# Feed-forward part of a fused attention and mixture-of-experts layer: another order of its matmuls, four inner banks, half tiles of the experts' rows, eight pieces at the end

## The chip, the cores and the metric

The kernel runs on one NeuronCore of a Trainium2 chip, in one launch. The metric is device time in microseconds (us), the median of several executions. The profile shows one further execution of the same program. Its span, from the first instruction to the last, is a little shorter than its device time.

## The reference

The input is 8 sequences of 512 tokens, 4096 tokens of 128 numbers, all in float32. The layer is two residual parts, each with a layer norm ahead of it:

```
x = x + attention(layernorm(x))
x = x + ffn(layernorm(x))
```

The attention (16 heads, 4 of them local, 12 with sorted buckets) takes most of the time and keeps its instructions, but for one `iota`. The feed-forward part is this, with S = 4096, E = 8 experts, capacity 512, 128 -> 512 -> 128 in each expert:

```
a = layer_norm(x, attn_nw, attn_nb)                 # a second norm, its own weights
gates = softmax(a @ wg); idx = argmax(gates)        # one expert a token
locations = running count of earlier tokens of the same expert
keep = locations < capacity
h   = gelu(a[tokens of e] @ inter_w[e] + inter_b[e])
moe = (h @ output_w[e] + output_b[e]) * gate        # back to the tokens' places
res = gelu(a @ res_inter_w + res_inter_b) @ res_output_w + res_output_b
coef = softmax(a @ res_coef)                        # 128 -> 2
out = res * coef[:, 0] + moe * coef[:, 1] + x
```

## The kernel before

The 4096 tokens are 32 tiles of 128 rows; eight residual groups of four tiles (512 tokens) go through the residual MLP, and each expert has 512 slots, so an expert and a group are the same size. `attention_block` handles 8 tiles a turn in four turns. During its turns it also norms and gates the tiles of the turn before, scatters their rows by slot to `disp` in HBM and leaves the transposed normed rows in `at`. So when `feed_forward_block` begins, three quarters of the tokens have been sent to their experts, and the last 8 tiles (`PART`, groups 6 and 7) have not. For those it must still do the two norms (DVE), the transposes and gates (TensorE), the choice and the slots (DVE, with one running count by matmul on TensorE, `G.prefix`), and eight indirect scatters (GpSimd, `disp`). Only when the last scatter has landed does SP load the experts' rows (`xe_all`).

The work of a group or an expert is two steps on TensorE. The inner step (`inner`, L1520) has four chunks `c`, each a float32 matmul of 512 columns (two instructions) into a 512-column bank of `ps_h`; ScalarE applies gelu from there into `h_t` (L1371). There are two such banks, so chunk `c` waits for the gelu of chunk `c - 2` (`h_done`). The outer step (`outer`, L1528) is 16 small products of 128 columns (32 instructions) into one 512-column bank of `ps_o`; VectorE adds the bias from there, and multiplies by the group's coefficient (`add_residual`, L1424 to L1431) or the expert's share (`finish_rows`, L1471 and L1476). The outer step of a group is issued after the inner step of the next one, so that gelu is done by then.

Each engine has an order written out by hand; semaphores tie them. TensorE's order:

```
inner0 inner1 outer0 inner2 outer1 | 8 transposes | inner3 | gates | outer2 | counts |
inner4 outer3 inner5 outer4 | columns(e0) | outer5 | inner(e0) columns(e1) |
three turns of [inner(e odd) columns(next) outer(e even) inner(next) columns(next) outer(e odd)] |
inner(e7) outer(e6) inner6 outer(e7) inner7 outer6 outer7
```

`columns` transposes the rows of an expert into `ps_t` (two banks; L1553), ScalarE applies the second norm's weights from there (`xe_t`, L1400). Gates and counts have a bank each, `ps_g` and `ps_l`. VectorE does the norms, then `add_residual(0)` and `(1)`, then the choice and the slots, then `(2)` and `(3)`; `(4)` and `(5)` stand behind the wait for the first experts' rows. For each expert GpSimd scatters four times 128 finished rows to `moe` in HBM, to the row that the token's number names (L1362). At the end SP waits for all scatters, loads `moe` in four pieces of 8 tiles (L1329), VectorE adds each to the residual sum in `x_sb` (L1510), and SP stores each (L1334). The token in partition p of tile t has number 128 t + p.

Of the kernel before, what the change touches and what calls it, by code (L numbers as in the profile page):

```python
# [304 lines left out]
def attention_block(nc, ctx, x_sb, ident, vecs, w_gate, base_dram, A):  # L305
# [264 lines left out]
    def _(pool):  # L570
        done = [0]

        def link(ins):
# [9 lines left out]
        nc.gpsimd.iota(view(x_sb, 0, P, BLOCK + D, [[ROW, TILES]]).bitcast(I32), pattern=[[P, TILES]], base=0,  # L583
                       channel_multiplier=1)
# [614 lines left out]
def feed_forward_block(nc, ctx, x_sb, ident, vecs, w_gate, base_dram, A, out):  # L1199
# [15 lines left out]
    KNOWN = GRP - 2  # L1215

# [63 lines left out]
    moe_in = [sem(f"moe_in{i}") for i in range(4)]  # L1280
    res_added = sem("res_added")
    BANKS = 2
# [13 lines left out]
    def _(sp):  # L1296
# [30 lines left out]
        for i in range(4):  # L1327
            t = TILES // 4
            sp.dma_start(mg[:, t * i:t * i + t, :],  # L1329
                         moe[t * P * i:t * P * (i + 1), :].rearrange("(t p) d -> p t d", p=P)).then_inc(moe_in[i], 16)  # L1330
        for i in range(4):
            t = TILES // 4
# [3 lines left out]
        sp.wait_ge(stored, 64)  # L1336

    @block.gpsimd
    def _(pool):
# [9 lines left out]
        nc.gpsimd.memset(moe_sb[:, 0:1], 0.0).then_inc(consts_ready, 1)  # L1349
# [17 lines left out]
    def gelu_steps(act, base, i, bias, chunks=range(CH)):  # L1367

        for c in chunks:
            act.wait_ge(h_full, base + (c + 1))  # L1370
            nc.scalar.activation(h_t[i][:, c * 512:c * 512 + 512], ps_h[:, (c % 2) * 512:(c % 2) * 512 + 512], GELU,  # L1371
# [3 lines left out]
    def _(act):  # L1375
        act.sem_inc(h_done, BANKS)

        def res_gelu(g, after=0):
            gelu_steps(act, (after + g) * CH, g % 2, lambda c: cols[:, c_rb1 + c:c_rb1 + c + 1])
# [6 lines left out]
        res_gelu(2)  # L1386
# [21 lines left out]
    def _(dve):  # L1408
# [7 lines left out]
        dve.sem_inc(o_done, BANKS)  # L1416

        def add_residual(g, after=0):
# [4 lines left out]
            dve.wait_ge(o_full, n + 1)  # L1423
            nc.vector.tensor_tensor(rv, ps_o[:, i * 512:i * 512 + 512].rearrange("p (t d) -> p t d", d=D),  # L1424
                                    view(res_b2, 0, P, 0, [[0, 4], [1, D]]), ALU.add).then_inc(o_done, 1)
            dve.wait_ge(o_done, BANKS + n + 1)
# [8 lines left out]

        layer_norm_stats(nc, link, lambda t: x1g[:, t, :], bn, ln_small, PART, 1e-5, var_ready)
# [3 lines left out]
        link(layer_norm_rows(nc, ln_small, y, lambda t: x1g[:, t, :], PART))  # L1440
        layer_norm_stats(nc, link, y, bn, ln_small, PART, 1e-12, var_ready)
# [10 lines left out]
        add_residual(1)  # L1452
# [13 lines left out]
        def finish_rows(turn, i):  # L1466

            ev = eo[i][:, :].rearrange("p (t d) -> p t d", d=D)
            dve.wait_ge(o_full, turn * 2 + (AHEAD + 1 + i))
            be = b2[:, bass.ds(turn * (2 * D) + i * D, D)].unsqueeze(1).to_broadcast([P, 4, D])  # L1470
            nc.vector.tensor_tensor(ev, ps_o[:, i * 512:i * 512 + 512].rearrange("p (t d) -> p t d", d=D),  # L1471
                                    be, ALU.add).then_inc(o_done, 1)
            dve.wait_ge(o_done, turn * 2 + (BANKS + AHEAD + i + 1))
            cols_e = xe_all[:, bass.ds(turn * (2 * CAP // P * ROW) + i * (CAP // P * ROW), CAP // P * ROW)]
            share = cols_e.rearrange("p (j r) -> p j r", r=ROW)[:, :, D + 1:D + 2].to_broadcast([P, CAP // P, D])
# [165 lines left out]
```

## Time and profile before

| | us |
|---|---|
| median of 3 runs (826.18 to 832.87) | 828.43 |
| the profiled execution, device time | 828.24 |
| its span | 826.5 |
| its feed-forward part, from its first instruction at 678.4 to the end | 148.1 |

In the rows below, a chain row is start, length, what was running; in a timeline, start, length, engine, line, operation, output<-input, count, and in brackets the idle time of the engine before it and what ended that. `x8` of the inner step is four chunks. SPq is SP issuing a DMA, not the transfer. The granted clock is a share of TensorE's full clock of 2.4 GHz.

### The profile page before, as it was taken

The page shows a single profiled execution, that of the slowest core. Times are in us where ns is not written, and L with a number is a line of the kernel's source. Part 1 is how long each engine was busy: PE and PEld are TensorE (multiplying, and loading weights), DVE is VectorE, ACT ScalarE, POOL GpSimd, SP SyncE. Part 2 cuts the span into 40 slices and gives each one's busy share as a digit, 9 for nine tenths or more (in the row PEclk, how much of TensorE's full clock was granted, in tenths as well). Part 3 has the DMA queues.
Part 4 walks back from the last instruction along what each step waited for, and adds up shares of the span by engine and source line. Part 5 has one row for each costly group of instructions (what it writes and reads, how often), then busy time and mean ns, then how long its engine had stood idle before and what let it go on. Part 6 is the DMA issues. An engine that isn't in the chain of part 4 may idle for free. (4 is left out here: it accounts for less than half of the span.)

```text
span 826.5 us, 20200 instructions
## 1 busy us (share of the span) xinstructions
PE 736.9 (89%) x7894; PEld 556.6 (67%) x7894; DVE 493.2 (60%) x1310; ACT 399.5 (48%) x680; POOL 122.8 (15%) x169
## 2 busy tenths in 40 slices
PE   0889999997999999879999998899999769979993
PEld 0566777774667767656768776667777765657663
DVE  6167775664777756738776467486855836521224
ACT  0556564644456555345565553564746214524430
POOL 9500101022010010300100103001000130213451
PEclk9989999999999999999999899999999968999997
DMA  8283314330222132302222324022133113032317
GB/s 226 47 244 65 61 30 98 65 67 25 54 53 52 47 83 52 87 6 53 53 52 65 65 52 115 2 60 57 42 88 63 41 47 128 16 128 74 108 48 216
DMA packets 65591, 60.65 MB, mean 73 GB/s; under 512 B 7862, under 2 KB 59740, under 8 KB 65372
## 3 DMA queue, kind: packets, MB, share of 16 engines
q1 hardware_dynamic: 63196, 54.57, 27.3%
q0 software_dynamic: 2304, 4.81, 1.6%
q8 instruction: 65, 1.06, 0.6%
q14 instruction: 26, 0.21, 0.1%
HBM read 15.82 MB, written 13.25 MB: 35 GB/s over the span
## 5 line engine op out<-in xcount | busy, mean ns | idle before, releaser
L1057 PEld LDWEIGHTS ps_o<-p_t,vals 128*64 128x64 f32 (+1 forms) x2048 | 67.1, 140 | 41.7 <-ACT p_t L746 31.7
L1057 PE MATMUL ps_o<-p_t,vals 128*64 128x64 f32 (+1 forms) x2048 | 74.9, 227 | 12.4 <-ACT p_t L746 6.3
L1038 PEld LDWEIGHTS ps_e<-ident,p_wide 128*128 128x128 f32 (+1 forms) x512 | 58.9, 140 | 34.3 <-DVE p_wide L471 22.3
L1131 PE MATMUL work<-xn_cur,w_qkv 128*128 128x512 f32 x160 | 80.3, 619 | 0.8 <-DVE r_exp L809 0.5
L1038 PE MATMUL ps_e<-ident,p_wide 128*128 128x128 f32 (+1 forms) x512 | 69.1, 279 | 11.4 <-DVE p_wide L471 11.2
L746 ACT COPY p_t<-ps_e 128x1024 f32<-128x1024 f32 (+1 forms) x64 | 64.7, 1011 | 29.8 <-PE ps_e L1038 29.4
L723 ACT COPY q_diag<-work 64x512 f32<-64x512 f32 x128 | 74.2, 580 | 8.4 <-PE work L1131 6.9
L1371 ACT ACTIVATE h_t<-ps_h,cols 128x512 f32<-128x512 f32 x64 | 43.9, 687 | 58.1 <-PE ps_h L1520 58.0
L1180 PE MATMUL work<-w_out,att_t 128*128 128x128 f32 x512 | 63.9, 284 | 6.1 <-ACT att_t L753 6.1
L753 ACT COPY att_t<-ps_o 128x512 f32<-128x512 f32 x64 | 37.7, 589 | 64.5 <-PE ps_o L1057 64.4
L672 ACT COPY v_nat<-work 128x512 f32<-128x512 f32 x64 | 37.4, 586 | 60.4 <-PE work L1123 60.3
L1180 PEld LDWEIGHTS work<-w_out,att_t 128*128 128x128 f32 x512 | 60.6, 198 | 7.5 <-ACT q_diag L723 5.8
L1123 PE MATMUL work<-w_qkv,xn_turned 128*128 128x256 f32 x256 | 63.2, 403 | 2.7 <-ACT xn_turned L666 2.7
L1027 PE MATMUL ps_s<-keys,q_diag 128*64 128x64 f32 x1536 | 57.4, 231 | 5.5 <-DVE s_masked L842 5.5
L471 DVE TENSOR_TENSOR p_wide<-probs,mask_sort 128x1024 f32<-128x1024 f32 x48 | 58.8, 1225 | 1.7
L1027 PEld LDWEIGHTS ps_s<-keys,q_diag 128*64 128x64 f32 x1536 | 51.4, 144 | 10.9 <-DVE s_masked L842 6.1
L1123 PEld LDWEIGHTS work<-w_qkv,xn_turned 128*128 128x128 f32 x256 | 50.7, 204 | 10.9 <-issue 3.1
L859 DVE TENSOR_REDUCE stat<-shifted 128x8 f32<-128x128 f32 (+1 forms) x64 | 19.3, 301 | 63.6 <-ACT shifted L740 63.6
L740 ACT ACTIVATE shifted<-shifted 128x128 f32<-128x128 f32 (+1 forms) x64 | 21.0, 328 | 66.4 <-DVE shifted L851 66.2
L1169 PEld LDWEIGHTS work<-r_t,k_nat 128*64 128x64 f32 x768 | 41.2, 137 | 17.2 <-issue 9.1
L1169 PE MATMUL work<-r_t,k_nat 128*64 128x128 f32 x768 | 49.9, 277 | 2.3
L957 DVE COPY keys<-work 128x512 f32<-128x512 f32 x48 | 33.2, 692 | 30.4 <-PE work L1169 29.9
(251 smaller groups left out, 1226.6 us busy)
## 6 DMA issues: line engine op xcount, KB each, us to landing
vals<-v_nat SPq DMA_DIRECT2D x192, 64.0 KB
vals<-v_re SPq DMA_DIRECT2D x192, 64.0 KB
vals<-v_nat SPq DMA_DIRECT2D x48, 80.0 KB
disp<-keys SPq DMA_DIRECT2D x1, 2112.0 KB, 8.9
xe_all<-disp SPq DMA_DIRECT2D x8, 264.0 KB, 4.1
x_sb<-in_x_dram SPq DMA_DIRECT2D x4, 512.0 KB, 7.4
moe<-keys SPq DMA_DIRECT2D x1, 2048.0 KB, 14.8
at<-a_cols SPq DMA_DIRECT2D x4, 512.0 KB, 2.7
```

The costliest lines, as they stand in the source:

```text
L471: return nc.vector.tensor_tensor(p_wide[:, 0:GROUPS * n].rearrange("p (a m b) -> p a m b", m=shape[1], b=shape[2]), view(probs, 0, P, 0, s ...
L723: ins = nc.scalar.copy(view(q_diag, 64 * j, 64, n * 1024 + j * HALF, [[64, 2 * GROUPS], [1, HALF]]), src[64 * j:64 * j + 64, :].rearrange( ...
L746: nc.scalar.copy(p_t[u % 2][0:n, :], ps_e[0:n, :]).then_inc(e_done, 1)
L753: nc.scalar.copy(att_t[:, pp * TOK + b * SEQ:pp * TOK + (b + 1) * SEQ], ps_o[:, :]).then_inc(o_done, 1)
L1027: last = nc.tensor.matmul(ps_s[64 * half:64 * half + 64, g * P:g * P + n], q_diag[:, o:o + 64], moving, start=True, stop=True)
L1038: last = nc.tensor.transpose(ps_e[0:n, g * P:g * P + P], p_wide[:, g * n:g * n + n], ident[:, :])
L1057: last = nc.tensor.matmul(ps_o[64 * j:64 * j + 64, g * 64:g * 64 + 64], vals[c % 2][0:n, o:o + 64], p[:, j], start=True, stop=True)
L1123: last = nc.tensor.matmul(w[:, h * 256:h * 256 + 256], xn_turned[:, (2 * n + h) * P:(2 * n + h) * P + P], w_qkv[:, 2048 + c * 256:2048 + c ...
L1131: nc.tensor.matmul(free_bank(step), w_qkv[:, o:o + P], tokens[:, part * 512:part * 512 + 512], start=True, stop=True).then_inc(work_full, 1)
L1169: last = nc.tensor.matmul(w[64 * j:64 * j + 64, t * P:t * P + P], k_nat[:, o:o + 64], r_t[:, h * P:h * P + P], start=True, stop=True)
L1180: last = nc.tensor.matmul(w[:, t * P:t * P + P], att_t[:, o:o + P], w_out[:, (2 * c + pp) * D:(2 * c + pp) * D + D], start=(pp == 0), stop ...
L1371: nc.scalar.activation(h_t[i][:, c * 512:c * 512 + 512], ps_h[:, (c % 2) * 512:(c % 2) * 512 + 512], GELU, bias=bias(c)).then_inc(h_done, 1)
```

## The change

- TensorE's order at the start: the transposes of the last 8 tiles go between the halves of inner2, the gates right behind inner2, the counts between the halves of inner3; outer1 and outer2 come after the gates and after inner3. ScalarE's order follows (two chunks of group 2, the transposed tiles, the other two, the exponential, then group 3).
- VectorE: the first norm's rows go to `moe_sb` (free until the end) in place of `y_rows`, so that adding them to `x1g` can come after the second norm's rows; `add_residual(1)` moves from before the choice to after the slots.
- `ps_h` has four banks, one for each chunk. Gates and counts use the two banks of `ps_t`.
- An expert's outer step writes two half tiles, one in each bank of `ps_o`, and signals each; VectorE does each half with two operations of 256 columns (four for an expert, two before), and GpSimd scatters two times 128 rows behind each half. The next expert's outer step waits until both halves have been read.
- Order at the end: inner(e7) outer(e6) outer(e7) inner6 inner7 outer6 outer7.
- The last additions are eight pieces of 4 tiles. A token's row in `moe` becomes 32 p + t, so that a load of a piece reads 2 KB for each partition in one run (16 KB from the next partition's), where it read rows of 512 B.

```diff
-        nc.gpsimd.iota(view(x_sb, 0, P, BLOCK + D, [[ROW, TILES]]).bitcast(I32), pattern=[[P, TILES]], base=0,
-                       channel_multiplier=1)
+        nc.gpsimd.iota(view(x_sb, 0, P, BLOCK + D, [[ROW, TILES]]).bitcast(I32), pattern=[[1, TILES]], base=0,
+                       channel_multiplier=TILES)
...
+    H_BANKS = CH
+    O_BANKS = 2
+    PIECES = 8
...
-    ps_h = psum("ps_h", 1024)
-    ps_o = psum("ps_o_b", 1024)
-    ps_g = psum("ps_g", 512)
-    ps_l = psum("ps_l", 512)
+    ps_h = psum("ps_h", H_BANKS * 512)
+    ps_o = psum("ps_o_b", O_BANKS * 512)
+    ps_g, ps_l = ps_t[:, 0:512], ps_t[:, 512:1024]
...
-                sp.wait_ge(o_full, turn * 2 + (AHEAD + 1 + i))
+                sp.wait_ge(o_full, turn * 4 + (2 * AHEAD + 2 + 2 * i))
                 load_w2(turn * 2 + (2 + i), i)
...
+        t = TILES // PIECES
+        for i in range(PIECES):
             sp.dma_start(mg[:, t * i:t * i + t, :],
-                         moe[t * P * i:t * P * (i + 1), :].rearrange("(t p) d -> p t d", p=P)).then_inc(moe_in[i], 16)
+                         moe[0:TILES * P, :].rearrange("(p t) d -> p t d", t=TILES)[:, t * i:t * i + t, :]).then_inc(moe_in[i], 16)
...
-            pool.wait_ge(eo_ready, e + 1)
             for j in range(4):
+                if j % 2 == 0:
+                    pool.wait_ge(eo_ready, 2 * e + j // 2 + 1)
...
-        res_gelu(2)
+        res_gelu(2, chunks=range(2))
         for n in range(2):
...
-        res_gelu(3)
+        res_gelu(2, chunks=range(2, CH))
         act.wait_ge(shift_ready, 1)
         nc.scalar.activation(G.gates[:, :], G.gates[:, :], ACT.Exp).then_inc(exp_ready, 1)
+        res_gelu(3)
...
-        nc.vector.tensor_tensor(x1g, x1g, yr[:, :, 0:D], ALU.add).then_inc(base_ready, 1)
         dve.wait_ge(var_ready, 2)
         layer_norm_scale(nc, link, ln_small, PART)
-        dve.wait_ge(base_ready, 1)
-        layer_norm_rows(nc, ln_small, y, y, PART).then_inc(rows_ready, 1)
+        layer_norm_rows(nc, ln_small, y, first_y, PART).then_inc(rows_ready, 1)
+        nc.vector.tensor_tensor(x1g, x1g, mg[:, 0:PART, :], ALU.add).then_inc(base_ready, 1)
...
         add_residual(0)
-        add_residual(1)
         dve.wait_ge(g_full, 1)
...
+            for half in range(2):
+                ev = eo[i][:, half * 256:half * 256 + 256].rearrange("p (t d) -> p t d", d=D)
+                dve.wait_ge(o_full, turn * 4 + (2 * AHEAD + 2 * i + half + 1))
+                ins = nc.vector.tensor_tensor(ev, ps_o[:, half * 512:half * 512 + 256].rearrange("p (t d) -> p t d", d=D), be, ALU.add)
...
+                nc.vector.tensor_tensor(ev, ev, share, ALU.mult).then_inc(eo_ready, 1)
...
-        def outer(base, passes, i, wb):
-            pe.wait_ge(h_done, base + (BANKS + CH))
-            pe.wait_ge(o_done, passes + 1)
+        def outer(base, emptied, i, wb, columns):
+            pe.wait_ge(h_done, base + (H_BANKS + CH))
+            pe.wait_ge(o_done, emptied + O_BANKS)
...
-            last.then_inc(o_full, 1)
+                if j % 2:
+                    last.then_inc(o_full, 1)
...
         def res_outer(g, after=0):
-            outer((after + g) * CH, after + g, g % 2, res_w2)
+            outer((after + g) * CH, AHEAD + E if after else g - 1, g % 2, res_w2, lambda j: g % 2 * 512 + j * D)
...
-            outer(turn * (2 * CH) + (AHEAD * CH + CH * i), turn * 2 + (AHEAD + i), i, w2[i])
+            outer(turn * (2 * CH) + (AHEAD * CH + CH * i), turn * 2 + (AHEAD + i), i, w2[i], lambda j: j // 2 * 512 + j % 2 * D)
 
         res_inner(0)
         res_inner(1)
         res_outer(0)
-        res_inner(2)
-        res_outer(1)
+        res_inner(2, chunks=range(2))
         pe.wait_ge(rows_ready, 1)
+        pe.wait_ge(vecs_done, 1)
...
-        res_inner(3)
+        res_inner(2, chunks=range(2, CH))
         pe.wait_ge(t_done, 2)
...
-        res_outer(2)
+        res_outer(1)
+        res_inner(3, chunks=range(2))
         pe.wait_ge(chosen_ready, 1)
         G.prefix(ps_l).then_inc(l_full, 1)
+        res_inner(3, chunks=range(2, CH))
+        res_outer(2)
...
         expert_outer(last_turn, 0)
+        expert_outer(last_turn, 1)
         res_inner(AHEAD, E)
-        expert_outer(last_turn, 1)
```

## Rows read from the trace of the kernel before

**Rows 1.** The page's first part: busy time and share of each engine.

```profile
PE 736.9 (89%) x7894; PEld 556.6 (67%) x7894; DVE 493.2 (60%) x1310; ACT 399.5 (48%) x680; POOL 122.8 (15%) x169
```

**Rows 2.** Stretches: length, busy time by engine, granted clock, DMA share, GB/s.

```profile
681.00:685.30 4.30, 3.78 (x4) 1.18 (x4) 3.92 (x22) 1.99 (x3) 0.00 (x0) 0.50 0.88 243
727.00:730.50 3.50, 0.16 (x2) 0.00 (x0) 0.47 (x2) 0.00 (x0) 0.00 (x0) 1.00 0.57 179
730.50:736.40 5.90, 5.88 (x37) 5.89 (x38) 2.28 (x4) 0.78 (x1) 0.00 (x0) 0.71 0.73 260
821.00:825.00 4.00, 0.00 (x0) 0.00 (x0) 0.52 (x1) 0.00 (x0) 0.00 (x0) 0.50 1.14 345
```

**Rows 3.** The chain of waits from the residual groups to the first expert.

```profile
687.79 3.86 PE ps_h L1520 x8
...
703.29 3.66 PE ps_h L1520 x8
706.95 1.69 PE ps_g L1575 x16
...
715.80 1.41 POOL disp L1355
...
725.10 2.28 DMA disp<-y_rows_b,slot_i_b
...
727.40 2.61 DMA xe_all<-disp
...
730.51 1.01 PE ps_t L1553 x4
731.53 4.85 PE ps_o_b L1528 x32
```

**Rows 4.** The chain of waits, one expert of the loop.

```profile
749.73 1.72 PE ps_h L1520 x4
...
751.46 1.99 PE ps_h L1520 x4
753.45 0.44 PE ps_t L1553 x4
753.89 3.57 PE ps_o_b L1528 x32
```

**Rows 5.** The chain of waits at the end.

```profile
797.49 0.96 POOL moe L1362
...
808.48 2.22 DMA moe<-eo,xe_all
...
820.29 1.22 DVE x_sb L1510
```

**Rows 6.** The timeline of TensorE's matmuls.

```profile
685.34 6.31 PE L1520 MATMUL ps_h<-a_t,x_sb 128*128 128x512 f32 x12 [0.41 <-ACT h_t L1371]
...
741.74 3.98 PE L1520 MATMUL ps_h<-xe_t,w 128*128 128x512 f32 x8 [1.18 <-ACT xe_t L1400]
...
806.34 7.31 PE L1528 MATMUL ps_o_b<-x_sb,h_t 128*128 128x128 f32 x64
```

**Rows 7.** The timeline of VectorE.

```profile
688.14 1.22 DVE L1442 TENSOR_TENSOR x_sb<-x_sb,y_rows_b 128x1024 f32<-128x1024 f32 x1
...
691.56 2.14 DVE L86 TENSOR_SCALAR y_rows_b<-y_rows_b,ln_small_b 128x128 f32<-128x128 f32 x8
...
708.68 0.23 DVE L244 TENSOR_REDUCE gate_small_b<-ps_g 128x8 f32<-128x64 f32 x1 [4.08 <-PE ps_g L1575]
...
712.03 0.18 DVE L267 TENSOR_SCALAR chosen_bf_b<-work_b 128x64 bf16<-128x64 f32 x1
...
714.83 0.17 DVE L302 TENSOR_TENSOR y_rows_b<-gate_small_b,gates_b 128x8 f32<-128x8 f32 x1
...
815.14 0.69 DVE L1431 TENSOR_TENSOR x_sb<-x_sb,res 128x512 f32<-128x512 f32 x1
```

**Rows 8.** DMA issues of the feed-forward part: count, KB each, median us to landing.

```profile
w<-in_output_w_dram SPq DMA_DIRECT2D x8, 256.0 KB, 2.9
```

More of the change, by code:

```diff
@@ L1279, in feed_forward_block @@
     sent = [sem(f"sent{i}") for i in range(2)]
-    moe_in = [sem(f"moe_in{i}") for i in range(4)]
+    moe_in = [sem(f"moe_in{i}") for i in range(PIECES)]
+    eo_link = sem("eo_link")
     res_added = sem("res_added")
-    BANKS = 2
     fin = sem("fin")
@@ L1326, in _ @@
             sp.wait_ge(sent[i], 64 * (E // 2))
[L1327 to L1328 removed]
+        t = TILES // PIECES
+        for i in range(PIECES):
             sp.dma_start(mg[:, t * i:t * i + t, :],
[L1330 to L1332 removed]
+                         moe[0:TILES * P, :].rearrange("(p t) d -> p t d", t=TILES)[:, t * i:t * i + t, :]).then_inc(moe_in[i], 16)
+        for i in range(PIECES):
             sp.wait_ge(fin, i + 1)
@@ L1375, in _, with res_gelu @@
     def _(act):
-        act.sem_inc(h_done, BANKS)
-        def res_gelu(g, after=0):
-            gelu_steps(act, (after + g) * CH, g % 2, lambda c: cols[:, c_rb1 + c:c_rb1 + c + 1])
+        act.sem_inc(h_done, H_BANKS)
+        def res_gelu(g, after=0, chunks=range(CH)):
+            gelu_steps(act, (after + g) * CH, g % 2, lambda c: cols[:, c_rb1 + c:c_rb1 + c + 1], chunks)
         act.wait_ge(vecs_full, 1)
@@ L1466, in finish_rows @@
         def finish_rows(turn, i):
[L1468 to L1473, printed above, removed]
-            cols_e = xe_all[:, bass.ds(turn * (2 * CAP // P * ROW) + i * (CAP // P * ROW), CAP // P * ROW)]
-            share = cols_e.rearrange("p (j r) -> p j r", r=ROW)[:, :, D + 1:D + 2].to_broadcast([P, CAP // P, D])
-            nc.vector.tensor_tensor(ev, ev, share, ALU.mult).then_inc(eo_ready, 1)
-        for g in range(2, AHEAD - 2):
+            be = b2[:, bass.ds(turn * (2 * D) + i * D, D)].unsqueeze(1).to_broadcast([P, 2, D])
+            cols_e = xe_all[:, bass.ds(turn * (2 * CAP // P * ROW) + i * (CAP // P * ROW), CAP // P * ROW)]
+            for half in range(2):
+                ev = eo[i][:, half * 256:half * 256 + 256].rearrange("p (t d) -> p t d", d=D)
+                dve.wait_ge(o_full, turn * 4 + (2 * AHEAD + 2 * i + half + 1))
+                ins = nc.vector.tensor_tensor(ev, ps_o[:, half * 512:half * 512 + 256].rearrange("p (t d) -> p t d", d=D), be, ALU.add)
+                if half:
+                    ins.then_inc(o_done, 1)
+                    dve.wait_ge(o_done, turn * 2 + (O_BANKS + AHEAD + i + 1))
+                else:
+                    ins.then_inc(eo_link, 1)
+                    dve.wait_ge(eo_link, turn * 2 + (i + 1))
+                share = cols_e.rearrange("p (j r) -> p j r", r=ROW)[:, 2 * half:2 * half + 2, D + 1:D + 2].to_broadcast([P, 2, D])
+                nc.vector.tensor_tensor(ev, ev, share, ALU.mult).then_inc(eo_ready, 1)
+        for g in range(1, AHEAD - 2):
             add_residual(g)
@@ L1505, in _ @@
         dve.wait_ge(res_added, GRP)
-        for i in range(4):
-            t = TILES // 4
+        t = TILES // PIECES
+        for i in range(PIECES):
             dve.wait_ge(moe_in[i], 16)
@@ L1514, in _, with inner, res_inner @@
         nc.tensor.transpose(ps_l[:, 0:VEC], vecs[0:VEC, :], ident[0:VEC, 0:VEC]).then_inc(vecs_full, 1)
-        def inner(base, wa, moving):
-            for c in range(CH):
+        def inner(base, wa, moving, chunks=range(CH)):
+            for c in chunks:
                 pe.wait_ge(h_done, base + (c + 1))
-                nc.tensor.matmul(ps_h[:, (c % 2) * 512:(c % 2) * 512 + 512], wa[:, c * P:c * P + P], moving,
+                nc.tensor.matmul(ps_h[:, c * 512:c * 512 + 512], wa[:, c * P:c * P + P], moving,
                                  start=True, stop=True).then_inc(h_full, 1)
-        def outer(base, passes, i, wb):
-            pe.wait_ge(h_done, base + (BANKS + CH))
-            pe.wait_ge(o_done, passes + 1)
+        def outer(base, emptied, i, wb, columns):
+            pe.wait_ge(h_done, base + (H_BANKS + CH))
+            pe.wait_ge(o_done, emptied + O_BANKS)
             for j in range(4):
                 for c in range(CH):
-                    last = nc.tensor.matmul(ps_o[:, i * 512 + j * D:i * 512 + j * D + D],
+                    last = nc.tensor.matmul(ps_o[:, columns(j):columns(j) + D],
                                             h_t[i][:, c * 512 + j * P:c * 512 + j * P + P],
                                             wb[:, c * D:c * D + D], start=(c == 0), stop=(c == CH - 1))
-            last.then_inc(o_full, 1)
-        def res_inner(g, after=0):
+                if j % 2:
+                    last.then_inc(o_full, 1)
+        def res_inner(g, after=0, chunks=range(CH)):
             if g < 2:
@@ L1539, in res_inner @@
                 pe.wait_ge(t_done, 2)
-            inner((after + g) * CH, res_w1, a_t[:, g * 512:g * 512 + 512])
+            inner((after + g) * CH, res_w1, a_t[:, g * 512:g * 512 + 512], chunks)
         def res_outer(g, after=0):
-            outer((after + g) * CH, after + g, g % 2, res_w2)
+            outer((after + g) * CH, AHEAD + E if after else g - 1, g % 2, res_w2, lambda j: g % 2 * 512 + j * D)
         def expert_inner(turn, i):
```

18 lines of the change are left out of this document (10 added, 8 removed).

## The prediction, made before the changed kernel was run

> **What bounds the kernel now.** The page's first part comes first: TensorE is busy 89% of the span [rows 1], and nothing else is near. But the change touches only the last 148 us, so that stage is read by itself, in three views. The chain of waits shows that the matmuls there stand one behind the other, with two exceptions: the dispatch of the last 8 tiles (slots, scatters, landing, load: 715.80 to 730.51) and the tail behind the last scatters (808.48 to the end) [rows 3, 5]. The timeline of TensorE tells where it stood still although it was the bound: 0.41 us for the third chunk of the first group, 1.18 us ahead of the second expert [rows 6], and inside most inner steps a little: the first two chunks of an expert take 1.72 us, the last two 1.99 [rows 4]. The table of stretches shows the one large stop, 727.0 to 730.5, where TensorE is busy for 0.16 us, and its sequel: the granted clock is 0.71 on average (part of the time 1.2 instead of 2.4 GHz) up to 736.4 [rows 2].
>
> So the stage is worth: what TensorE does not have to wait for, and what of the tail goes.
>
> **The change, part by part.** The sum is made against the profiled execution, 828.24 us of device time and 826.5 of span.
>
> *Four inner banks.* An inner step whose chunks never wait takes 2 x 1.72 = 3.44 us [rows 4]. It takes 3.72 in an expert (1.72 + 0.01 + 1.99) and 3.66 in a residual group [rows 3, 4]. With four banks chunk c waits for the gelu of the same chunk one step earlier, which is long done. Eight experts: 8 x 0.28 = 2.2 us; groups 2 to 7: 6 x 0.22 = 1.3. At the start the stop of 0.41 us goes, where chunk 2 waits for the first gelu behind ScalarE's table load, and 0.42 of the step behind it (3.86 - 3.44) [rows 3, 6]: 0.8 us. What could be late next is gelu itself; the outer step waits for all four chunks of its group, but another step lies between, except at the gates, where gates and the outer step of the group before come first. That costs nothing. Banks: 4.3 us.
>
> *The dispatch, earlier.* I redo the start of the part with these durations. Outer0 began at 691.65 (687.79 + 3.86, rows 3), now 690.85, and ends at 694.4 (3.57 us, rows 4). Two chunks: 696.1. The transposes need the second norm's rows. Those were ready at 693.70 (691.56 + 2.14), and the addition of 1.22 us that stood ahead of them goes behind [rows 7]: 692.5, no wait. Transposes (twice the 0.44 of [rows 4]) 697.0, two chunks 698.7, gates (1.69, rows 3) 700.4. ScalarE has the two transposed halves done by 698.4. VectorE went from the first reduction of the gates at 708.68 to the choice at 712.21 (3.53 us, with the exponential on ScalarE in between) [rows 7]: 703.9. TensorE has outer1 until 704.0 and two chunks until 705.7, so the counts wait for nothing, with 1.8 us to spare. From the choice to the slots, the counts among them, went 2.8 us (712.21 to 715.00, rows 7), of which I give TensorE's counts 0.4: counts done 706.1, slots 708.5. Slots to the landing of the eighth scatter took from 715.00 to 727.38 [rows 3, 7], 12.4 us: 720.9. From there to the first expert's transposes on TensorE, load and copy, went 3.1 us (727.38 to 730.51): 724.0. TensorE meanwhile: two chunks 707.8, outer2 711.35, then twice (3.44 + 3.57) to 725.4, where it wants the first expert's columns. They are ready 1.4 us before. So the stop of 3.35 us is gone, and its sequel too: the transposes took 1.01 us instead of 0.44 and outer5 4.85 instead of 3.57 [rows 3, 4], 1.85 us. Dispatch: 5.2 us. This cover of 1.4 us is the tightest of the forecast.
>
> What else this move issues: `add_residual(1)` now stands behind the slots (708.5) on VectorE; outer3, which needs that bank, comes at 714.8. The eight scatters are issued on GpSimd some 6.5 us earlier, and SP, which waits for them, has nothing else queued. The stop ahead of the second expert, 1.18 us [rows 6], stays: ScalarE must finish four gelus before it turns to the second expert's columns. Gates and counts in the banks of the transposes wait only for what is read anyway (ScalarE's copies; the choice).
>
> *Half tiles.* VectorE does four operations on 256 columns for an expert. Their length isn't in the trace; one of 512 columns takes 0.69 [rows 7], so each lies between 0.35 and 0.69 and all four between 1.4 and 2.8 us, against 1.4 now, in a period of 7.45 (3.44 + 0.44 + 3.57). Hidden; if it were not, each expert would pay the surplus. The wait for both halves ahead of the next outer step has 3.9 us of inner step and columns as its cover, except once: outer(e7) directly behind outer(e6) waits for the last half's reading, 0.1 + 0.35 to 0.69. I take +0.5 us on TensorE's path.
>
> *Order and pieces at the end.* TensorE's last matmul ends at 813.65 now [rows 6]. From it go 4.3 + 5.2 and comes 0.5: 804.65. The last scatters are no longer behind inner6: outer(e7) ends at about 790.7 (inner(e7) ended at 792.1, five periods of 7.73 us and one inner step after 749.73 [rows 4]; less 9.0, plus two outer steps of 3.57 and the 0.5). Eight scatters at 1.26 us from 786 on end by 796; the last lands 2.22 us after its start [rows 5]: 797.1. The loads took 9.6 us from there to the last addition (810.70 to 820.29): 806.7 at the rate of now. VectorE's three operations behind outer7 end 2.18 us behind it (813.65 to 815.83, rows 6 and 7): 806.85. So loads are hidden, and the eight additions run at VectorE's pace of 0.6 to 0.7 us, faster than the stores: 2.1 MB at 345 GB/s, the rate of the stretch with stores alone [rows 2], are 6.1 us. First addition 0.69, 807.55; then stores: fixed part as in a load of 256 KB, 2.9 - 0.76 us of data = 2.1 [rows 8], and 6.1 of data: 815.8, and 0.3 to the end of the span: 816.1. The tail is thus 11.45 us behind TensorE instead of 12.85: -1.4. Bounds: 0 if eight pieces cost SP as much as they give, -2.6 if issue is fully hidden.
>
> Sum: 4.3 + 5.2 - 0.5 + 1.4 = 10.4 us. 828.24 - 10.4 = 817.8; the median was 0.2 above the profiled execution: **818.0**.
>
> *Clock.* At the start TensorE runs at half clock, to 685.3 at least, and nothing ahead of it changes [rows 2]. Where such a stretch ends can differ between executions; I price one stretch more or less at what the one at 730 cost, 1.85 us either way. With the other bounds (tail, the 0.5) the forecast's own range is 815 to 821.
>
> **Rivals.**
>
> *The dispatch is late all the same* (10%). The first scatter took 1.41 us [rows 3], beside VectorE's additions, where one of the experts' takes 0.96 [rows 5]. If all eight were slowed so by VectorE's work beside them, 7 x 0.45 = 3.2 us come on top, 1.8 more than the cover, and with a half-clock stretch behind the stop (1.85) it is 821.6. Against it: all eight end within 12.4 us, which leaves the other seven about 1.3 us each, the pause between two among it, though VectorE worked beside some of them.
>
> *Four banks give nothing* (9%). If the 1.99 of the last two chunks is not the wait for gelu but something that any bank order has, 4.3 us stay: 822.3. For the wait: the first two chunks have their banks free and take 1.72 at the same clock, and the 0.27 appears exactly at the chunk that waits for a gelu begun 0.86 us earlier, with 0.69 us of gelu and two handovers in between. The Trainium skill speaks for the rival: TensorE: Matmul & The Clock Gate, section HAM oscillation, reports of one matmul kernel that PSUM double-buffering on top of a warm loop gave no further gain (125.5 us against 126.6). By that the sum would be 822.3 too; the 1.99 against 1.72 speaks against applying it here.
>
> *The tail gives nothing* (7%): stores in eight pieces end where four would, or VectorE's wait for all residual sums holds them: 820 to 821.
>
> *Slower than before* (2%). The loads of `moe` now walk through HBM at 16 KB from partition to partition, 2 KB each. No transfer in this trace does that. If the rate fell, loads would set the end: the last piece must land 4 us before the end (addition 0.69, fixed 2.1, data 0.76, 0.3). To reach 826.5 and more it would have to land after 822.5, 25 us behind the last scatter: under 87 GB/s of 2.1 MB. Down to 170 GB/s nothing is seen, since the last piece is wanted only at 811. The loads and stores around it ran at 260 to 345 [rows 2]. The Trainium skill warns of just this (DMA: Bandwidth & Descriptors, section Latency and other measured facts: row pitches at large powers of two, 207 GB/s at 512 KiB and 103 at 4 MiB). By the worst of its figures, an estimate from that page, the loads would take 20 us, and the end would be near 823, still before 826.5; no run here shows it.
>
> That the change does not do what it says is the first two together (under 1%): at most 826.
>
> **Chances.** The forecast 70%, the rivals 10, 9, 7 and 2, something that I don't see 2. A change of about 1% (8.3 us) is what a measurement can tell here, so faster means under 820.1: nine tenths of the forecast and a quarter of the first three rivals: 0.69. Within 1%: 0.28; slower: 0.03. The range takes in the forecast's bounds, one us more below, and each of the first three rivals alone: 814.0 to 823.0.
>
> **What the profile after would show.** Inner steps of 3.44 us without a longer second half; transposes near 696 and gates near 699; the counts at 706; the first expert's columns at 725 with no idle time ahead and no fall of the clock; an expert every 7.45 us; 0.5 us idle ahead of outer(e7); TensorE's end near 804.7; the loads of `moe` landed before VectorE's last residual addition; stores back to back at about 345 GB/s. Wrong would make it: expert rows that land after 725, gelu that holds an outer step, or a new stop with a fall of the clock behind it.

## Result, and the profile after

The changed kernel takes 819.72 us (median of 4 runs, 818.57 to 822.22); the kernel before took 828.68 on the same chip (4 runs). The ratio is 0.9878, with a 95% interval of 0.9831 to 0.9925: faster by about 9 us, where 818.0 was forecast. A run more than 1.5% above the fastest of its kernel is left out of the ratios, not out of the medians. The profiled execution took 818.57 us with a span of 816.8; before 828.24 and 826.5.

The attention part ahead does not take the same time in each execution (the first inner matmul begins between 676.4 and 685.8 us in the profiles below), so the stage is measured within the trace: from the first matmul of outer0 to the end of the span, split at TensorE's last matmul. Before it was 135.01 us (691.49 to 826.5): 122.16 and a tail of 12.85. After it is 126.20: 114.19 and 12.01. The experiments below are given in the same way.

The page, its first part:

```profile
PE 729.3 (89%) x7894; PEld 557.1 (68%) x7894; DVE 496.2 (61%) x1330; ACT 399.0 (49%) x680; POOL 123.4 (15%) x169
```

TensorE has the same 7894 instructions and is busy 7.6 us less than in [rows 1]. But 2.2 of these lie ahead of the first inner matmul, where its instructions are the same (609.5 us busy before, 607.3 after). In the stage, from the first matmul of outer0 to the last matmul, before and after (length, busy time of TensorE, of its weight loads, of VectorE, ScalarE and GpSimd, granted clock, DMA share, GB/s):

```profile
691.49:813.65 122.16, 117.49 (x690) 83.99 (x688) 35.33 (x84) 48.85 (x71) 38.86 (x40) 0.99 0.20 69
690.55:804.74 114.19, 112.40 (x690) 84.54 (x688) 38.85 (x100) 48.73 (x71) 39.39 (x40) 1.00 0.27 88
```

Of the 8.0 us by which the stage became shorter, 5.1 are busy time: rows that became shorter, inner steps that had a wait for gelu inside and matmuls at half clock. Only 2.9 are idle time. The share of the whole span, 89% in both, tells nothing of it.

The chain of waits of the changed kernel, from the residual groups to an expert of the loop, and its end:

```profile
696.88 1.72 PE ps_h L1529 x4
698.60 1.69 PE ps_t L1585 x16
...
705.71 0.19 PE ps_t L274 x8
...
721.73 3.57 PE ps_o_b L1537 x32
725.30 0.44 PE ps_t L1563 x4
725.74 3.57 PE ps_o_b L1537 x32
...
749.52 3.44 PE ps_h L1529 x8
...
786.35 0.44 DVE eo L1477
...
786.92 3.81 PE ps_o_b L1537 x32
790.73 6.87 PE ps_h L1529 x16
797.60 7.16 PE ps_o_b L1537 x64
...
806.96 0.69 DVE x_sb L1519
```

Against [rows 3] the slots, scatters and loads have left the chain: the first expert's columns (725.30) stand directly behind an outer step and take 0.44 us, the outer step behind them 3.57, at full clock. Against [rows 4] the inner step is one row of 3.44 instead of 1.72 and 1.99. What is new is the VectorE row ahead of outer(e7).

The timeline of VectorE, of GpSimd and of SP's queue, the rows that decide:

```profile
723.81 0.43 DVE L1468 COPY xe<-xe_all 128x512 f32<-128x512 f32 x1 [3.33 <-DMA xe_all<-disp]
740.33 0.43 DVE L1477 TENSOR_TENSOR eo<-ps_o_b,b 128x256 f32<-128x256 f32 x1 [8.50 <-PE ps_o_b L1537]
806.96 4.91 DVE L1519 TENSOR_TENSOR x_sb<-x_sb,moe_sb 128x512 f32<-128x512 f32 x8
```
```profile
709.03 1.41 POOL L1356 DMA_INDIRECT disp<-y_rows_b,slot_i_b  x1 [29.11 <-DVE y_rows_b L302]
718.40 0.96 POOL L1356 DMA_INDIRECT disp<-y_rows_b,slot_i_b  x1 [0.30 <-issue]
```
```profile
797.15 3.65 SPq L1331 DMA_DIRECT2D moe_sb<-moe  x8
807.68 5.85 SPq L1335 DMA_DIRECT2D out_dram<-x_sb  x8
```

The first expert's rows are ready at 724.24 (723.81 + 0.43); TensorE reaches their transposes at 725.30. The cover is 1.06 us. At the end the first addition stands directly behind VectorE's residual work, with no wait for a load.

The table of stretches at the end (length, busy time by engine, granted clock, DMA share, GB/s):

```profile
799.00:801.00 2.00, 2.00 (x20) 2.00 (x19) 0.00 (x0) 0.00 (x0) 0.00 (x0) 1.00 1.03 345
801.00:803.00 2.00, 2.00 (x20) 2.00 (x19) 1.73 (x3) 0.00 (x0) 0.00 (x0) 1.00 0.90 282
803.00:805.00 2.00, 1.74 (x16) 1.55 (x14) 0.57 (x2) 0.00 (x0) 0.00 (x0) 1.00 0.82 301
810.00:812.00 2.00, 0.00 (x0) 0.00 (x0) 1.86 (x4) 0.00 (x0) 0.00 (x0) 0.50 0.99 286
812.00:814.00 2.00, 0.00 (x0) 0.00 (x0) 0.00 (x0) 0.00 (x0) 0.00 (x0) 0.50 1.00 293
```

Nearly all of the loads of `moe` run under matmuls (44 GB/s are left in 805 to 807, nothing after). The stores then move 286 to 293 GB/s (271 in their last 2 us), where the forecast had taken the 345 of [rows 2].

### The profile page after: what moved, and what is told of

It is laid out like the page before. It is cut to its first block and busy times, and to the rows that moved or that the text cites. A ratio compares the mean times of both kernels' runs of the same rounds, so it can differ in the third digit from the quotient of the medians.

```text
span 816.8 us, 20237 instructions
## 1 busy us (share of the span) xinstructions
PE 729.3 (89%) x7894; PEld 557.1 (68%) x7894; DVE 496.2 (61%) x1330; ACT 399.0 (49%) x680; POOL 123.4 (15%) x169
## 3 DMA queue, kind: packets, MB, share of 16 engines
q8 instruction: 65, 1.06, 0.5%
## 5 line engine op out<-in xcount | busy, mean ns | idle before, releaser
L1180 PE MATMUL work<-w_out,att_t 128*128 128x128 f32 x512 | 65.8, 290 | 6.1 <-ACT att_t L753 6.1
L1180 PEld LDWEIGHTS work<-w_out,att_t 128*128 128x128 f32 x512 | 62.6, 203 | 7.6 <-ACT q_diag L723 5.8
```

What stands on the lines that cost most here:

```text
L1180: last = nc.tensor.matmul(w[:, t * P:t * P + P], att_t[:, o:o + P], w_out[:, (2 * c + pp) * D:(2 * c + pp) * D + D], start=(pp == 0), stop ...
```

## The experiments

Each is an edit of the changed kernel, except where it says otherwise. The measure is the one above. The difference in it is quoted against 126.20. Where an expectation names the time of the whole part, its difference to the changed kernel's 138.7 is what compares with the difference here.

**Two inner banks** (what are the four worth?)

```diff
-    H_BANKS = CH
+    H_BANKS = 2
...
-                nc.tensor.matmul(ps_h[:, c * 512:c * 512 + 512], wa[:, c * P:c * P + P], moving,
+                nc.tensor.matmul(ps_h[:, (c % 2) * 512:(c % 2) * 512 + 512], wa[:, c * P:c * P + P], moving,
```

> The changed kernel with two inner banks again (chunk c uses bank c % 2), all else as changed. The feed-forward part lasted 148.1 us before and 138.7 us after, from its first instruction to the end of the span. Theory: the long second half of an inner step (1.99 against 1.72 us) is the wait for gelu two chunks earlier, so it comes back in 14 of 16 inner steps (not in groups 2 and 3, whose halves are apart now), 0.2 to 0.28 us each, and 0.8 at the start: about 4 us, the part lasts 142.7 us. Rival: the time of an inner step doesn't hang on the banks, and the steps were shortened by the order: 138.7 us.

129.45 (117.43 and 12.02): 3.25 us longer, all of it on TensorE; about 3.2 was expected behind outer0 (4.0 without the 0.8 at the start, which this measure leaves out). Time 823.32 us, ratio to the kernel before 0.9933 [0.9906, 0.996]. The chain of waits and one row of TensorE's timeline of this kernel:

```profile
748.77 1.72 PE ps_h L1529 x4
...
750.51 1.99 PE ps_h L1529 x4
```
```profile
690.04 6.41 PE L1529 MATMUL ps_h<-a_t,x_sb 128*128 128x512 f32 x12 [0.41 <-ACT h_t L1373]
```

The 1.99 of [rows 4] and the stop of 0.41 of [rows 6] are back, with nothing else changed. The banks cause both.

**Start as before** (the transposes, gates, counts and `add_residual(1)` at their old places, four banks kept)

```diff
-        res_inner(2, chunks=range(2))
+        res_inner(2)
+        res_outer(1)
...
-        res_inner(2, chunks=range(2, CH))
+        res_inner(3)
...
-        res_outer(1)
-        res_inner(3, chunks=range(2))
+        res_outer(2)
...
```

> The changed kernel with the order before at the start (transposes behind outer1, gates behind inner3, counts behind outer2, the second residual group's additions ahead of the choice), four banks kept. Theory: TensorE reaches the first expert's columns at the same time as in the changed kernel, some 47 us into the part, and the rows come some 3.8 us later; with the half clock behind it 5.6 us: the part lasts 144.3 us, with a stop of 3 to 4 us and a fall of the clock in the trace. Rival: four banks alone bring the dispatch forward as much as TensorE, so that the stop mostly closes: 139 to 140.5 us.

131.94 (119.93 and 12.01): 5.74 longer, where 5.6 was expected. Time 825.64, ratio 0.9939 [0.9906, 0.9971]. TensorE's timeline and the stretch behind the stop:

```profile
726.64 0.78 PE L1563 MATMUL ps_t<-ident,xe 128*128 128x128 f32 x4 [3.76 <-DVE xe L1468]
727.21 5.29 PE L1537 MATMUL ps_o_b<-x_sb,h_t 128*128 128x128 f32 x32
```
```profile
726.60:732.00 5.40, 5.36 (x33) 5.36 (x34) 2.31 (x4) 0.78 (x1) 0.00 (x0) 0.68 0.82 285
```

The stop comes back, and the fall of the clock behind it. The stop is longer than in the kernel before, whose row is this:

```profile
730.51 1.01 PE L1553 MATMUL ps_t<-ident,xe 128*128 128x128 f32 x4 [3.35 <-DVE xe L1464]
```

Counted from outer0, TensorE with four banks arrives 0.8 us earlier at the wait (34.88 us against 35.67), and the rows come only 0.4 earlier (38.64 against 39.02).

**End order as before** (`inner6` between outer(e6) and outer(e7))

```diff
         expert_outer(last_turn, 0)
-        expert_outer(last_turn, 1)
         res_inner(AHEAD, E)
+        expert_outer(last_turn, 1)
```

> The changed kernel with inner6 between outer(e6) and outer(e7) again, as before the change. I count from the first matmul of the first residual group's outer step to the end of the span (135.0 us before, 126.2 after), because the half clock ahead of it differs between executions. Theory: in the changed kernel the last eight scatters stand one behind the other on GpSimd anyway, and the loads of moe land before VectorE wants them, so the order buys nothing that reaches the end; it costs TensorE's stop of 0.61 us between the two outer steps, which inner6 covers here: 125.6 us. Rival, the prediction's reading: this order is what puts the loads under the matmuls, and without it they are late: 127 us or more.

125.34 (113.34 and 12.00): 0.86 *shorter*, where 0.6 was expected. Median 817.51 of 4 runs (805.37 to 818.71), too scattered for an interval. TensorE and SP:

```profile
789.05 3.73 PE L1537 MATMUL ps_o_b<-w,h_t 128*128 128x128 f32 x32
...
796.06 7.31 PE L1537 MATMUL ps_o_b<-x_sb,h_t 128*128 128x128 f32 x64
```
```profile
798.39 3.66 SPq L1331 DMA_DIRECT2D moe_sb<-moe  x8
```

The stop ahead of outer(e7) is gone. The loads are issued 5.0 us ahead of TensorE's end (803.4) instead of 7.6, which is still enough: the tail has not grown.

**Whole tiles** (an expert's outer step writes one bank; VectorE does it in two operations of 512 columns; GpSimd waits once for four scatters)

```diff
-            for half in range(2):
-                ev = eo[i][:, half * 256:half * 256 + 256].rearrange("p (t d) -> p t d", d=D)
+            ev = eo[i][:, :].rearrange("p (t d) -> p t d", d=D)
...
-            outer(turn * (2 * CH) + (AHEAD * CH + CH * i), turn * 2 + (AHEAD + i), i, w2[i], lambda j: j // 2 * 512 + j % 2 * D)
+            outer(turn * (2 * CH) + (AHEAD * CH + CH * i), turn * 2 + (AHEAD + i - 1), i, w2[i], lambda j: i * 512 + j * D)
```

> The changed kernel with an expert's outer step into one bank and two operations of 512 columns on VectorE, as before; four scatters behind the whole; TensorE waits for the group two back. Theory: the halves buy only time that the loads of moe have to spare (landed by 805.3, first addition at 807.0), and cost TensorE 0.6 us between outer(e6) and outer(e7): the part lasts 138.1 us. Rival: the last scatters come some 2 us later and this goes through to the end: 140 us or more.

125.46 (113.34 and 12.12): 0.74 shorter, where 0.6 was expected. Time 819.45, ratio 0.9875 [0.9828, 0.9923]. TensorE's timeline has outer(e6) and outer(e7) as one run:

```profile
783.65 7.31 PE L1531 MATMUL ps_o_b<-w,h_t 128*128 128x128 f32 x64
```

Loads are issued 4.7 us ahead of TensorE's end (800.30 against 804.97).

**Both undone: end order and whole tiles**

> The changed kernel with both edits undone that bring the last scatters forward: an expert's outer step into one bank with whole tiles, and inner6 between outer(e6) and outer(e7). Eight pieces, rows of 32 p + t, four inner banks and the order at the start stay. Either edit undone alone left the tail behind TensorE's last matmul at 12.0 to 12.1 us. Theory: the loads are hidden even with neither, since each piece is wanted later than the one ahead of it: 125.3 us from the first outer step, 113.3 us of it up to TensorE's last matmul, tail 12.0. Rival: one of the two is needed, and with neither the loads set the end: a tail of 13 us or more, VectorE idle ahead of its additions, 126.3 us or more.

126.01 (113.34 and 12.67): 0.19 shorter. Time 816.90, ratio 0.9841 [0.9756, 0.9926]. SP's issues, the additions on VectorE, a stretch with the last loads and the stores, and two behind it:

```profile
798.02 3.96 SPq L1331 DMA_DIRECT2D moe_sb<-moe  x8
803.67 6.51 SPq L1335 DMA_DIRECT2D out_dram<-x_sb  x8
```
```profile
802.95 4.90 DVE L1513 TENSOR_TENSOR x_sb<-x_sb,moe_sb 128x512 f32<-128x512 f32 x8
```
```profile
805.00:809.00 4.00, 0.00 (x0) 0.00 (x0) 2.86 (x5) 0.00 (x0) 0.00 (x0) 0.52 1.10 347
809.00:811.00 2.00, 0.00 (x0) 0.00 (x0) 0.00 (x0) 0.00 (x0) 0.00 (x0) 0.50 1.09 324
811.00:812.00 1.00, 0.00 (x0) 0.00 (x0) 0.00 (x0) 0.00 (x0) 0.00 (x0) 0.50 1.01 301
```

Now the loads are issued only 2.7 us ahead of TensorE's end (800.74), and the tail grows by 0.66 us. The theory fell; of the rival, the 13 us and the idle time on VectorE did not come either. VectorE does not wait even here: what is late is the stores, since the loads still run when the first of them is issued (at 803.67, 5.7 us behind the first load; the last packet of the loads ends at 806.6). So the three kernels together say: each of the two edits alone brings the loads forward far enough, both together cost TensorE 0.85 us and save 0.66 of tail. Of the pair one alone is worth 0.55 to 0.67 us, the two together -0.2.

**Rows as before** (the rows of `moe` numbered 128 t + p again, so that loads read runs of 512 B; the `iota` that numbers the tokens goes back with it)

```diff
...
-                         moe[0:TILES * P, :].rearrange("(p t) d -> p t d", t=TILES)[:, t * i:t * i + t, :])...
+                         moe[t * P * i:t * P * (i + 1), :].rearrange("(t p) d -> p t d", p=P))...
```

> The changed kernel with a token's row in moe at 128 t + p again, so that eight loads read rows of 512 B and not runs of 2 KB. Theory: the loads take 1 to 2 us more, from the first issue to the last landing, and stay hidden piece by piece: 126.2 us from the first outer step, no change. Rival: the runs of 2 KB are what makes the loads fit: 127 us or more.

126.16 (114.19 and 11.97): no change. Time 818.01, ratio 0.9898 [0.9831, 0.9966]. SP, and two stretches with loads:

```profile
792.62 4.88 SPq L1331 DMA_DIRECT2D moe_sb<-moe  x8
```
```profile
794.50:796.50 2.00, 2.00 (x21) 2.00 (x20) 0.00 (x0) 0.00 (x0) 0.00 (x0) 1.00 1.05 307
796.50:798.50 2.00, 2.00 (x21) 2.00 (x20) 1.75 (x3) 0.00 (x0) 0.00 (x0) 1.00 1.10 293
```

Runs of 2 KB make SP's issue 1.2 us shorter for eight loads (3.65 against 4.88). The rates are much alike: 345, 282 and 301 GB/s in three stretches of 2 us with 2 KB, 307 and 293 with 512 B. Neither is on the path.

**Four pieces at the end** (`PIECES = 4`; do larger stores give back the 345 GB/s?)

> The changed kernel with four pieces of 8 tiles at the end (loads, additions and stores), rows of moe as changed. Theory: eight stores of 256 KB run at 286 to 293 GB/s where the four of 512 KB before reached 345 with stores alone; four give that rate back (6.1 us in place of 7.4) and lose 0.55 us by the longer first addition: 125.5 us from the first outer step. Rival: the pieces' size doesn't set the rate, and the longer first addition and last store cost: 126.8 us or more.

126.76 (114.19 and 12.58): 0.56 longer. Time 818.46, ratio 0.9883 [0.9845, 0.9922]. The stores of this kernel:

```profile
809.00:811.00 2.00, 0.00 (x0) 0.00 (x0) 0.00 (x0) 0.00 (x0) 0.00 (x0) 0.50 1.00 293
```

The theory that small pieces made the stores slower fell: pieces twice as large run at the same rate. The eight are worth 0.56 us; the first addition is 0.53 shorter (0.69 against 1.22).

**The kernel before, with its stores behind all loads** (do stores run at 345 only where they begin among loads?)

```diff
-            dve.wait_ge(moe_in[i], 16)
+            if i == 0:
+                for k in range(3, -1, -1):
+                    dve.wait_ge(moe_in[k], 16)
```

> The kernel before, but VectorE's first addition waits until all four loads of moe have landed, so that no store overlaps a load. The stores of the kernel before moved 345 GB/s in their last 4 us, those of the changed kernel 271 to 293 with pieces of 256 KB and of 512 KB alike. Theory: the rate of the kernel before is left over from the loads that ran ahead of and beside the stores; without them its stores fall to 280 to 300 GB/s. Rival: something else of the changed kernel slows them; here they keep 340 GB/s or more.

One run, 832.0 us; 139.13 (122.11 and 17.02). Its stores:

```profile
825.00:827.00 2.00, 0.00 (x0) 0.00 (x0) 0.00 (x0) 0.00 (x0) 0.00 (x0) 0.50 0.99 286
827.00:829.00 2.00, 0.00 (x0) 0.00 (x0) 0.00 (x0) 0.00 (x0) 0.00 (x0) 0.50 0.99 291
```

The same stores of the same kernel run at 286 to 291 GB/s instead of 345 when none of them begins before the loads have ended. In the stretch of [rows 2] (821 to 825) no load was left either, the last had landed when the last addition began at 820.29 [rows 5]; but its stores had begun among them. So the rate hangs on how the stores begin, and not only on what runs beside them in the stretch. That stores keep 345 once they began among loads holds for the kernel before alone: with both edits undone the 347 still have loads in them, and behind these come 324 and then 301; with early pieces (below) 294 to 310 follow. What in the beginning does it is not shown. The edit also changes the pauses between the stores (issued 1.1 to 1.7 us apart in the kernel before, 1.1 here), and it is one run.

**Pieces early** (on from the result: additions of the first pieces go into VectorE's gaps between residual groups)

```diff
-        for g in range(AHEAD, GRP):
-            add_residual(g, E)
-        dve.wait_ge(res_added, GRP)
-        for i in range(PIECES):
...
+        dve.wait_ge(res_added, AHEAD)
+        add_pieces(0, 2)
+        add_residual(AHEAD, E)
+        add_pieces(2, 4)
+        add_residual(AHEAD + 1, E)
+        dve.wait_ge(res_added, GRP)
+        add_pieces(4, PIECES)
```

> The changed kernel with VectorE's last additions taken apart: pieces 0 and 1, then residual group 6, pieces 2 and 3, residual group 7, pieces 4 to 7, so that stores begin while TensorE still works. Theory: in the changed kernel the loads of moe have landed by 805.3 and wait for the last residual sum, and the 7.4 us of stores begin only behind it; early pieces put half of the stores under the matmuls: the part lasts 134.5 to 135.5 us. Rival: the end is set by VectorE's additions and by loads and stores sharing the DMA engines (4 MB in all at 290 to 345 GB/s from 798.3 on, 12 to 14.5 us), and little is won: 137 to 138.5 us.

122.77 (114.19 and 8.58): 3.43 shorter, all of it tail, where 3.2 to 4.2 were expected. Time 813.77, ratio 0.9831 [0.978, 0.9881]. VectorE and SP:

```profile
795.04 1.48 DVE L1518 TENSOR_TENSOR x_sb<-x_sb,moe_sb 128x512 f32<-128x512 f32 x2 [8.38 <-DMA moe_sb<-moe]
...
801.97 2.50 DVE L1518 TENSOR_TENSOR x_sb<-x_sb,moe_sb 128x512 f32<-128x512 f32 x4
```
```profile
795.86 9.14 SPq L1335 DMA_DIRECT2D out_dram<-x_sb  x8
```

The first pieces' stores now run under the last matmuls, and only four additions stand behind the residual sums. The profiled execution gained 2.7 us more at the start, by its clock (below); that belongs to no edit.

**Pieces early, and the second expert's columns ahead of the first expert's inner step**

```diff
+        expert_columns(0, 1)
         expert_inner(0, 0)
-        expert_columns(0, 1)
```

ScalarE follows: both experts' rows ahead of the first gelu, and each next expert's ahead of its own.

> The kernel with the last additions taken apart (122.8 us from the first outer step), and the second expert's columns transposed ahead of the first expert's inner step, so that ScalarE evicts them before it turns to gelu. Theory: the stop of 1.19 us ahead of the second expert goes and all behind it comes as much earlier: 121.5 us. Rival: ScalarE is late with the first expert's gelu, and the stop only moves to its outer step: 122.5 to 123 us.

121.58 (112.74 and 8.84): 4.62 shorter, and 1.19 less than with early pieces alone. Median 814.7 of 6 runs, which scatter too much (800.83 to 822.43) to tell it by time. The stop of 1.19 us is gone; inner(e0) and inner(e1) are one run. The row of the changed kernel, and of this one:

```profile
734.37 3.70 PE L1529 MATMUL ps_h<-xe_t,w 128*128 128x512 f32 x8 [1.19 <-ACT xe_t L1403]
```
```profile
731.05 7.03 PE L1546 MATMUL ps_h<-xe_t,w 128*128 128x512 f32 x16
```

TensorE's part is 1.45 us shorter (the tail 0.26 longer): the 1.19, and 0.26 by which the inner step directly behind the stop was longer than the others (3.70 against 3.44).

**The last one and the changed kernel again, side by side**

> The changed kernel once more, beside the best version on the same chip. If what differs between its profile and those of the experiments ahead of the first outer step (6.97 to 10.45 us from the first inner matmul to it) is only where the half clock ends, the part from the first outer step on lasts 126.2 us again, within 0.1, whatever the whole takes. Rival: the later stages scatter too: off by 0.5 us or more. The ratio to the kernel before should lie at 0.985 to 0.991.

> The version with the last additions taken apart and the second expert's columns ahead, once more: 121.6 us from the first outer step, 4.6 less than the changed kernel, so a ratio to the kernel before that lies 0.005 to 0.006 under the changed kernel's: 0.979 to 0.985. Rival: what it wins at the end is within the scatter of the attention part and can't be told from the changed kernel: the same ratio.

The changed kernel: 126.20 (114.19 and 12.01), the same to 0.01 us as the first time; 818.74, ratio 0.9886 [0.9848, 0.9923]. The other: 121.41 (112.74 and 8.67); 815.17, ratio 0.9824 [0.978, 0.9868]. That is 4.8 us in the stage and 3.6 in the median. The intervals of the ratios overlap a little (0.9848 to 0.9868), so by time alone the advantage is likely and not sure; in the trace it repeats.

## Why the prediction was right, and where its terms were off

The sum was 10.4 us, the two profiled executions differ by 9.7. The steps of the argument came nearly where they were put: gates at 698.60 (698.7 forecast), counts at 705.71 (706), the first expert's columns at 725.30 (725.4), inner steps of 3.44, TensorE's end at 804.74 (804.65). By term:

| term | forecast | measured | by |
|---|---|---|---|
| four banks | 4.3 | 3.25 behind outer0; ahead of it not separable from the clock | two banks |
| dispatch | 5.2 | 5.21 in the two traces, 5.74 undone alone | before and after; start as before |
| halves and end order | -0.5 on TensorE, loads hidden | -0.85 on TensorE, +0.66 of tail | both undone |
| pieces | in the tail's 1.4 | 0.56 | four pieces |
| tail in all | 1.4 | 0.84 | profile after |

Part of the agreement is luck. That TensorE's end is off by 0.09 us only is two errors against each other: outer0 began 0.30 us earlier than forecast (690.55 against 690.85), and halves and order cost 0.35 more than forecast. Of the 9.75 us of span between the two profiles 8.81 lie in the stage; 0.65 lie in inner0 and inner1 ahead of it, and 0.28 in an earlier start of the part. Neither of the last two is more than what two executions of the same changed kernel differ by (0.39 in the start of the part; 1.02 in these two steps, see the last section).

*Banks.* The reading of 1.99 against 1.72 as a wait for gelu was right. The rival "four banks give nothing", 9%, is refuted by the run with two. Of the forecast, 3.5 us lay behind outer0 (2.2 and 1.3); 0.44 of it was for groups 2 and 3, whose halves stand apart in the changed kernel, so the run with two banks does not bring that back: 3.25 measured for the other twelve steps, against 3.1 forecast for them. At the start the stop of 0.41 us is the banks' (it comes back with two), but what it was worth can't be told from the clock of that stretch. The report weighed there (the Trainium skill, TensorE: Matmul & The Clock Gate, section HAM oscillation: in one kernel PSUM double-buffering gave no further gain on a warm loop) does not carry over: here two more banks took 0.28 us from each expert's inner step.

*Dispatch.* The 5.2 stands in the two traces: from the start of the stop to the end of outer5 the kernel before takes 9.22 us (730.51 - 3.35 = 727.16 to 731.53 + 4.85 = 736.38, rows 3), the changed kernel 4.01 for the same two steps (725.30 to 729.31). Undone alone it is 5.74, of which 0.41 is the longer stop: with two banks TensorE comes later to the wait, and less of it is left. The cover that the prediction called its tightest, 1.4 us, was 1.06. The rival "late all the same", 10%, did not come: of eight scatters the first took 1.41 us, the last 0.96, so VectorE's work beside them did not slow them all.

*Halves and end order.* The weak step is a reading: "loads are hidden" was credited to halves and order together, without asking which of the two is needed. The runs show that either edit alone hides the loads, at a lead of 4.7 to 5.0 us of the loads' issue over TensorE's end; at 2.7 (and 2.9 before) they are not hidden. Doing both moved the lead to 7.6 and bought nothing more. The price, named as 0.5, was 0.85 in TensorE's end: 0.61 of idle time, and 0.24 by which outer(e7) behind it is longer (3.81 us instead of 3.57). VectorE's new operation, bounded by 0.35 and 0.69, takes 0.43.

*Tail.* The mis-sized term: 11.45 us forecast, 12.01 measured. From the end of the first addition (807.65) to the end are 9.1 us. At 286 to 293 GB/s 2.1 MB are 7.2 to 7.3 us, where 6.1 were put in; the remaining 1.8 were put at 2.4. The rate was read from a stretch with stores alone, as the prediction said, but of stores that had begun among loads; the row itself did not show that this matters, the kernel before with its stores behind all loads did. The rival "the tail gives nothing", 7%, did not come, but only 0.84 of the 1.4 did.

*Slower.* The rival by the row pitch of 16 KB (2%) did not come: 282 GB/s at the least in the stretches with these loads, and undoing the new order of rows changed nothing. The figures that the Trainium skill gives (DMA: Bandwidth & Descriptors, section Latency and other measured facts: 103 GB/s at a pitch of 4 MiB) are for pitches that no run here has.

What the prediction missed: the tail's 12 us could be cut not by pieces alone but by the places of their additions. In the run with early pieces the first load is added 2.9 us behind its issue (792.16 to 795.04, the wait for it included), so in the changed kernel the first piece lay ready from about 800 (an estimate, 797.15 + 2.9), while all additions stood behind both groups, at 806.96. That (3.3 us of tail), with the stop of 1.19 us that the prediction saw and called unchanged (1.45 with the longer step behind it), is the 4.8 us of the last kernel.

## What to carry to other kernels

Read the bound engine's busy time as well as its idle time: an inner step whose second half is longer than its first is a wait that no idle column shows, and it comes with every expert. When two edits bring the same transfer forward, price them together and ask which lead is already enough; the second one only pays its cost. A DMA rate is only good for a forecast if the transfers it is read from began as those forecast will: on an empty queue, or among others; and among others it was not one rate here either.

## What the runs showed of the hardware that was not expected

The clock at the start of this part does not end its half-speed stretch at the same place in each execution. From the first inner matmul to outer0, the same 16 instructions of inner0 and inner1 took 9.69 us in the profile of the changed kernel and 8.67 when it was profiled again:

```profile
680.86 9.85 PE L1529 MATMUL ps_h<-a_t,x_sb 128*128 128x512 f32 x16 [2.47 <-DMA a_t<-at]
```
```profile
681.25 8.83 PE L1529 MATMUL ps_h<-a_t,x_sb 128*128 128x512 f32 x16 [2.50 <-DMA a_t<-at]
```

They took 6.97 in the runs with early pieces and with four pieces, though these edits do not touch the stage, and 10.45 with two banks, where the edit adds the stop of 0.41. The stretch in the changed kernel and in the one with early pieces:

```profile
680.80:686.20 5.40, 5.34 (x7) 2.24 (x8) 4.99 (x27) 2.55 (x3) 0.00 (x0) 0.50 0.77 226
```
```profile
678.50:685.50 7.00, 6.91 (x16) 3.14 (x17) 6.49 (x37) 5.51 (x8) 0.00 (x0) 1.00 0.89 280
```

At a granted clock of 0.50 (1.2 GHz) against 1.00 (2.4 GHz) this is worth 2.7 us between these two executions (9.69 against 6.97), more than most terms of the forecast. What decides it is open. It is why the stage was measured from outer0.

A step directly behind a stop of TensorE is longer than the same step without a stop ahead of it, at full clock too: inner(e1) 3.70 against 3.44 us, outer(e7) 3.81 against 3.57. So a stop costs about 0.25 us more here than its idle time. About 0.16 of that is overlap: without a stop ahead, an inner step is 3.60 us long in the timeline and 3.44 in the chain, since it begins before the step ahead of it has ended.

Stores from the same buffers ran at 271 to 293 GB/s where they began on an empty queue. Where the first of them began among loads they were faster behind the last load: 344 to 349 GB/s to their end, nearly 5 us after it, in the kernel before; 324 and then 301 with both edits undone; 294 to 310 with early pieces. With whole tiles, where loads and stores overlap for 0.3 us only, they ran at 284 to 296. The runs show the dependence, not its cause.
